# The last group of column transforms issued behind the first layer's first step

## The chip, the cores and the metric

One Trainium2 chip, 8 cores, the same program on each with its own four images. The metric is device time in microseconds of the slowest core. All arithmetic is float32.

## The reference

The input is 32 images of 56x56 pixels with 64 channels. First a 3x3 depthwise convolution without its centre tap plus the image, then one transformer-like block:

```
x = x + afno(ln(x));  x = ln(x);  x = x + galerkin(x);  x = ln(x);  x = x + mlp(x)
afno(x):  xf = rfft2(x)                       # rows, then columns; 29 column frequencies
          o1 = relu(xf @ w1 + b1)             # complex, 16 blocks of 4 channels -> 32 hidden
          o2 = o1 @ w2 + b2                   # complex, 32 -> 4
          out = irfft2(softshrink(o2, 0.01)) + x
```

The change sits in `afno`, between the second half of `rfft2` and the first layer (`w1`).

## The kernel before, in words

A core works on two pairs of images, one pair after the other (`pair_programs`, pair 0 and pair 1). Each engine has a program written out by hand, in order; semaphores join them. Within a pair the order is: transposes of the row spectrum (L940), column transforms (L949), the two layers of `afno`, the inverse transforms, the attention with its linear products, the MLP. During pair 0 GpSimd and VectorE also run the convolution of the next pair.

**Column transforms.** The 29 column frequencies are cut into 8 groups, `KW_JOBS`, of 4, 3, 4, 3, 4, 3, 4, 4. Group g has one PSUM bank, bank g. For each frequency TensorE multiplies a transposed tile of 112 rows with a 112x112 matrix; one such matmul shows as two records, so there are 58 in a pair. A group first waits until the transposed tile was copied to SBUF (`zt_act` for even groups, `zt_dve` for odd ones), and ends with `dh_mm`. Then ScalarE copies the even groups (L1222, `f_act`) and VectorE the odd ones (L1387, `f_dve`) to `f_sb`. Before its first copy of them VectorE adds a correction to one column of bank 0 (L1382), and behind its last one it adds another to the zero frequency of the row spectrum in SBUF (L1391, 56 elements a partition).

**The move.** The 8 groups form four quarters of two groups. When both copies of a quarter n are there, SP issues four SBUF to SBUF transfers (L923), two for each image b, into `f_mov`. They raise `m_in[n][b]`.

**First layer.** There are 8 steps, `STEPS`, one for each quarter and image: (0,0), (0,1), (1,0) and so on. `layer1(step, sub)` issues 8 jobs a step (L970), four in each half `sub`, every one on 32 rows of the array and into bank `l1_bank(step, j)` = (step + j) % 8. A job shows as two records. Step 0 waits for `m_in[0][0]`, and its job j for the copy that emptied bank j. In a later step job j < 7 goes into the bank of job j + 1 of the step before and waits for its relu; job 7 of step 1 goes into bank 0 and waits for relu 0.

**Relus.** ScalarE takes the even jobs (L1233), VectorE the odd ones (L1402), in order, 4 each in a step (`hidden`).

**Second layer.** `layer2(step)` (L983) follows step + 1 of the first layer on TensorE: 8 matmuls (16 records) of full height and 32 columns, into the bank that the first layer leaves free, `l2_bank(step)`. ScalarE copies it out with a bias (`above`, L1242), VectorE cuts it to a band (`band`, L1413) and GpSimd subtracts (L1647). From step 1 on VectorE runs `hidden(step)` and then `band(step - 1)`.

**GpSimd in pair 0.** Ahead of its first L1647 it runs five taps of the next pair's convolution, each a product (L1634) and a sum (L1636), on 128x880 elements.

Of the kernel before, what the change touches and what calls it, by code (L numbers as in the profile page):

```python
# [26 lines left out]
B, H, W, C = 32, 56, 56, 64  # L27
# [17 lines left out]
T2 = 2 * W  # L45
# [6 lines left out]
KW_JOBS = [j for k, n in QUARTERS for j in ((k, 4), (k + 4, n - 4))]  # L52
# [9 lines left out]

def l1_bank(step, j):
    return (step + j) % 8


def l2_bank(step):
    return l1_bank(step + 1, 0)


ST_BANKS = [l1_bank(LAST_STEP, j) for j in range(2, HC)] + [l2_bank(LAST_STEP - 1), l2_bank(LAST_STEP)]
POOL_TAPS_FIRST = 5
UC = FF // P
# [197 lines left out]
def build(nc, x, out, groups, places):  # L271

    ctx = ExitStack()
    with ctx:
# [6 lines left out]
        def sem(name):  # L281
            s = ctx.enter_context(nc.semaphore(name))
            sems.append(s)
            return s
# [33 lines left out]
        tk_tile = tk[:, :].rearrange("p (t c) -> p t c", c=P)  # L318
# [33 lines left out]
        ps = ctx.enter_context(nc.psum_tensor("ps", [P, 8, BANK], F32))  # L352
# [32 lines left out]
        def bank(b, n, parts=P):  # L385

            return ps[0:parts, b, 0:n]

        def quarter(n):

            k, m = QUARTERS[n]
            return slice(k * H, (k + m) * H)
# [9 lines left out]
        def frequencies(g):  # L402

            first, n = KW_JOBS[g]
            return (f_sb.rearrange("p (r k h) -> p k r h", r=2, h=H)[:, first:first + n],
                    bank(g, n * T2).rearrange("p (k r h) -> p k r h", r=2, h=H))

        def norm_values(eng, t, done):

# [28 lines left out]
        def wait_shared(eng, even, odd, job):  # L438

            if job % 2 == 0:  # L440
                eng.wait_ge(even, job // 2 + 1)
            else:
                eng.wait_ge(odd, job // 2 + 1)
# [353 lines left out]
        def pair_programs(pair):  # L797
# [7 lines left out]
            zt_act, zt_dve, f_act, f_dve, relu_act, relu_dve, l1_mm, l2_mm = (sem(f"{n}_{pair}") for n in (  # L805
                "zt_act", "zt_dve", "f_act", "f_dve", "relu_act", "relu_dve", "l1_mm", "l2_mm"))
# [17 lines left out]
            def wait_hid_slot(eng, step):  # L824

                if step >= 2:
                    eng.wait_ge(l2_mm, step - 1)

            def wait_relu(eng, job):

                step, c = divmod(job, HC)
                on_dve = sum(len(chunks) for chunks in RELU_DVE[:step]) + sum(d <= c for d in RELU_DVE[step])
                if c in RELU_DVE[step]:
                    eng.wait_ge(relu_dve, on_dve)
                else:
                    eng.wait_ge(relu_act, job + 1 - on_dve)
# [93 lines left out]
            def pair_tensor(pe):  # L930

                pe.wait_ge(spectrum_copied, NT // 4)
                for g in ZT_ORDER:
                    first, n = KW_JOBS[g]
# [4 lines left out]
                    for i, k in enumerate(range(first, first + n)):  # L939
                        mm = pe.transpose(ps[0:T2, g, i * P:(i + 1) * P], flat[:, k * T2:(k + 1) * T2], eye[:, :])  # L940
# [2 lines left out]

                if pair == 0:
                    pe.wait_ge(kept_in, 16)
                for g, (first, n) in enumerate(KW_JOBS):
                    wait_shared(pe, zt_act, zt_dve, g)
                    for i, k in enumerate(range(first, first + n)):
                        mm = pe.matmul(ps[:, g, i * T2:(i + 1) * T2], tk_tile[0:T2, k, :],  # L949
                                       wt["k_dft_h"][:, :], start=True, stop=True)  # L950
                    mm.then_inc(dh_mm, 1)

                def layer1(step, sub):

                    n, b = STEPS[step]
                    cols = QUARTERS[n][1] * H
                    if sub == 0:
                        pe.wait_ge(m_in[n][b], 32 * (pair + 1))
                    for g in range(ROW_TILES):
                        j = sub * ROW_TILES + g  # L960
                        if step == 0:
                            wait_shared(pe, f_act, f_dve, j)
                        elif j < HC - 1:
                            wait_relu(pe, (step - 1) * HC + j + 1)
                        elif step == 1:
                            wait_relu(pe, 0)
                        else:
                            pe.wait_ge(below_out, shrunk + step - 1)
                        rows = slice(32 * g, 32 * g + 32)
                        pe.matmul(bank(l1_bank(step, j), cols), l1_w[rows, sub * P:(sub + 1) * P], f_mov[rows, b, quarter(n)],  # L970
                                  start=True, stop=True).then_inc(l1_mm, 1)

                def layer2(step, half):

                    cols = QUARTERS[STEPS[step][0]][1] * H
                    if half == 0 and step < LAST_STEP:
                        wait_relu(pe, (step + 1) * HC)
                    for last in (2, 3):
                        wait_relu(pe, step * HC + half * ROW_TILES + last)
                    for q in range(ROW_TILES):  # L980
                        j = half * ROW_TILES + q
                        c = CHUNK_OF[j]
                        mm = pe.matmul(ps[32 * q:32 * q + 32, l2_bank(step), 0:cols],  # L983
                                       wt["w_l2"][:, c * 32:(c + 1) * 32], f_hid[:, step % 2, j, 0:cols],
                                       start=(half == 0), stop=(half == 1))
                    if half == 1:
                        mm.then_inc(l2_mm, 1)
# [18 lines left out]
                for step in range(len(STEPS)):  # L1006
                    for sub in range(2):
                        layer1(step, sub)
                    if step >= 1:
                        for half in range(2):  # L1010
                            layer2(step - 1, half)
# [6 lines left out]
                for part in range(4):  # L1018
# [3 lines left out]
                    for i in range(4):  # L1022
                        for ri, name in enumerate(("k_idft_re", "k_idft_im")):
                            for odd in range(2):
                                k = 8 * part + 2 * i + odd
                                if k < KW:
                                    rows = slice(odd * HS, odd * HS + H)
                                    mm = pe.matmul(ps[:, ST_BANKS[2 * part + odd], i * T2:(i + 1) * T2],  # L1028
                                                   tk_part[rows, k // 2, ri, :], wt[name][rows, :],
                                                   start=(ri == 0), stop=(ri == 1))  # L1030
# [51 lines left out]
                for t in range(NT // 4 + 5):  # L1082
# [4 lines left out]
                    if t >= 5:  # L1087
                        g = t - 5
                        pe.wait_ge(ln2_out, groups_done + g + 1)
                        pe.wait_ge(ones_out, groups_done + g + 1)  # L1090
                        for s in range(4):
                            mm = pe.transpose(ps[:, g, s * T2:(s + 1) * T2], tk_tile[0:T2, 4 * g + s, :],
                                              eye[0:T2, 0:T2])
# [33 lines left out]
                for g in range(NT // 4):  # L1127
                    for s in range(4):
                        mm = pe.matmul(ps[0:T2, g, s * P:(s + 1) * P], x3[:, (4 * g + s) * T2:(4 * g + s + 1) * T2], mix[:, :],
                                       start=True, stop=True)  # L1130
# [54 lines left out]
                for c in range(whole_chunks(final)[-1] + 1, NCH):  # L1185
# [3 lines left out]
                    first, second, _, last = NEXT_GROUPS[c]  # L1189
# [180 lines left out]
            def pair_vector(dve):  # L1370
# [3 lines left out]
                for g in range(1, 8, 2):  # L1374
                    first, n = KW_JOBS[g]
# [6 lines left out]
                dve.tensor_scalar(ps[:, 0, 0:1], ps[:, 0, 0:1], dc_s[:, :], None, ALU.add).then_inc(dc_in, 1)  # L1382


                for g in range(1, 8, 2):
                    dve.wait_ge(dh_mm, steps_done + g + 1)
                    dve.tensor_copy(*frequencies(g)).then_inc(f_dve, 1)  # L1387


                dve.wait_ge(zt_mm, steps_done + 1)  # L1390
# [3 lines left out]
                def hidden(step):  # L1394

                    cols = QUARTERS[STEPS[step][0]][1] * H
                    wait_hid_slot(dve, step)
                    for c in range(HC):
                        if c in RELU_DVE[step]:
                            job = step * HC + c  # L1400
                            dve.wait_ge(l1_mm, job + 1)
                            dve.tensor_scalar(f_hid[:, step % 2, c, 0:cols], bank(l1_bank(step, c), cols),  # L1402
                                              wt["b_l1"][:, CHUNK_OF[c]:CHUNK_OF[c] + 1], 0.0, ALU.add, ALU.max)\
                               .then_inc(relu_dve, 1)

                def band(step):

                    n, b = STEPS[step]
                    first, count = QUARTERS[n]
                    dve.wait_ge(below_out, shrunk + step + 1)  # L1410
                    if step >= 2:
                        dve.wait_ge(spec_out, shrunk + step - 1)
                    dve.tensor_scalar(over[:, step % 2, 0:count * H].rearrange("p (k h) -> p k h", h=H),  # L1413
                                      spec[:, b, first:first + count, 0:H], 0.0, 2 * LAM, ALU.max, ALU.min).then_inc(over_out, 1)
# [17 lines left out]

                for step in range(len(STEPS)):
                    hidden(step)
                    if step >= 1:
                        band(step - 1)
                shrink_last()
# [45 lines left out]
                for t in range(NT // 4 + 2):  # L1483
# [10 lines left out]
                    if t >= 2:  # L1494
                        g = t - 2
# [243 lines left out]
```

## Time and profile before

| | us |
|---|---|
| median of 3 runs | 356.38 (356.19 to 358.18) |
| the profiled execution | 356.74 |
| its span on the slowest core, core 0 | 354.4 |
| spans of all cores | 350.8 to 354.4 |

The span runs from the first to the last instruction of a core; the execution's own time has in addition what lies around it. Rows name an engine (PE TensorE, PEld its weight loads, DVE VectorE, ACT ScalarE, POOL GpSimd, SP or SPq the queue that issues transfers), a line of the kernel, the operand written and those read, the shape and the number of instructions merged. Times are microseconds from the start of the span unless marked ns. A merged row's duration goes from its first start to its last end.

### The profile page before, as it was taken

To read this page: it belongs to the slowest core of one execution; us is meant where nothing else is said; L and a number is where in the kernel's file an instruction comes from. 1 tells how busy PE (TensorE), PEld (TensorE's weight loads), DVE (VectorE), ACT (ScalarE), POOL (GpSimd) and SP (SyncE) were. 2 spreads that over 40 slices of the span, in tenths; PEclk is the share of its full clock that TensorE was granted. 3 is DMA by queue.
4 is the path that set the end of the run, shared out by engine and by line. 5 is a ranking of instruction groups with operands and counts; after the bars stand their busy time and mean duration, and the time that the engine had idled before them with its cause. 6 is when DMAs were issued, how large, how long until landed. Compare 5 with 4: busy or idle time off the path is not lost.

```text
span 354.4 us, 6958 instructions; the slowest of 8 cores (350.8 to 354.4 us)
## 1 busy us (share of the span) xinstructions
PE 329.1 (93%) x2702; PEld 212.5 (60%) x2702; DVE 238.7 (67%) x442; ACT 220.5 (62%) x451; POOL 105.6 (30%) x120
## 2 busy tenths in 40 slices
PE   0999989999989998999999999999997998999993
PEld 0579963469648885434555994349755887444431
DVE  3978477865797958998466458976599968811111
ACT  1188557860588939656645638872379948676660
POOL 2335993369114811333400001330003740100000
PEclk9999999999998999999999999999999999999998
DMA  7841061000000000001010035000000000001011
GB/s 169 272 129 59 4 148 42 0 2 2 2 0 1 4 0 2 0 0 80 0 52 27 2 95 122 0 2 2 2 0 0 4 0 2 0 0 49 31 52 54
DMA packets 4895, 12.48 MB, mean 35 GB/s; under 512 B 896, under 2 KB 3712, under 8 KB 4608
## 3 DMA queue, kind: packets, MB, share of 16 engines
q1 hardware_dynamic: 4864, 12.04, 11.7%
q8 instruction: 22, 0.36, 0.4%
q14 instruction: 9, 0.07, 0.1%
HBM read 5.50 MB, written 3.21 MB: 25 GB/s over the span
## 4 chain that ended last, share of the span: by engine, by line
PE 79%; DVE 11%; ACT 5%; DMA 2%; issue 2%; SPq 0%; DVEq 0%
PE ps L1163 12%; PE ps L1149 12%; PE ps L970 7%; PE ps L983 7%; PE ps L1061 5%; PE ps L1077 4%; PE ps L949 4%; PE ps L1028 3%; PE ps L1040 3%; PE ps L550 2%; PE ps L1068 2%; DMA xin<-in_x_dram 2%; PE ps L1050 2%; DVE tk L1499 2%; PE ps L1002 2%; PE ps L863 2%
## 5 line engine op out<-in xcount | busy, mean ns | idle before, releaser
L1359 ACT ACTIVATE big<-ps,up_b 128x448 f32<-128x448 f32 x112 | 60.6, 649 | 27.9 <-PE ps L1149 27.8
L1149 PE MATMUL ps<-u_sb,up_w 64*128 64x448 f32 x224 | 50.6, 560 | 2.5 <-ACT u_sb L1339 2.1
L1163 PE MATMUL ps<-big,kept_w 128*64 128x448 f32 x224 | 45.6, 546 | 0.0
L1674 POOL TENSOR_SCALAR ostage<-u_sb,second_w,y_b 128x448 f32<-128x448 f32 x14 | 18.8, 1341 | 82.8 <-DVE u_sb L1571 59.1
L1149 PEld LDWEIGHTS ps<-u_sb,up_w 64*128 64x128 f32 x224 | 22.2, 186 | 28.0 <-issue 16.5
L1233 ACT ACTIVATE big<-ps,kept_w 128x392 f32<-128x392 f32 (+1 forms) x64 | 33.1, 602 | 6.9 <-PE ps L970 6.9
L1402 DVE TENSOR_SCALAR big<-ps,kept_w 128x392 f32<-128x392 f32 (+1 forms) x64 | 36.2, 631 | 0.1
L1647 POOL TENSOR_TENSOR sx<-sx,sq 128x392 f32<-128x392 f32 (+1 forms) x14 | 14.6, 1042 | 68.7 <-DVE sq L1413 68.7
L478 DVE SCALAR_TENSOR_TENSOR x<-xin,first_w,x 128x440 f32<-128x440 f32 (+8 forms) x21 | 30.1, 1431 | 0.5
L970 PE MATMUL ps<-parts,l_w 32*128 32x392 f32 (+1 forms) x256 | 29.0, 532 | 1.0 <-DVE big L1402 1.0
L1061 PE MATMUL ps<-kv_w,flat 128*112 128x256 f32 x112 | 29.4, 388 | 0.0
L1163 PEld LDWEIGHTS ps<-big,kept_w 128*64 128x64 f32 x224 | 14.7, 136 | 22.3 <-issue 16.7
L1578 DVE TENSOR_TENSOR ostage<-ps,ostage 128x448 f32<-128x448 f32 x14 | 8.7, 622 | 23.9 <-PE ps L1163 23.7
L983 PE MATMUL ps<-big,kept_w 128*32 128x392 f32 (+1 forms) x256 | 24.7, 509 | 0.0
L1664 POOL TENSOR_TENSOR khat<-big,kv_rstd 112x256 f32<-112x256 f32 x28 | 17.9, 643 | 18.2 <-DVE kv_rstd L1472 16.4
L970 PEld LDWEIGHTS ps<-parts,l_w 32*128 32x128 f32 x256 | 14.4, 183 | 14.4 <-issue 9.9
L1634 POOL TENSOR_SCALAR tap_p<-xin,first_w 128x880 f32<-128x880 f32 (+3 forms) x8 | 19.6, 2456 | 9.7 <-DMA xin<-in_x_dram 9.1
L1571 DVE COPY u_sb<-ps 128x448 f32<-128x448 f32 x12 | 7.5, 622 | 20.9 <-PE ps L1121 20.9
L482 DVE TENSOR_REDUCE ln_sum<-sq 112x8 f32<-112x512 f32 x28 | 18.7, 673 | 2.3 <-ACT sq L643 2.3
L1061 PEld LDWEIGHTS ps<-kv_w,flat 128*112 128x112 f32 x112 | 18.5, 182 | 2.6
L1462 DVE TENSOR_REDUCE kv_sum<-big 112x64 f32<-112x512 f32 x28 | 18.4, 656 | 2.1 <-ACT big L1278 2.1
L550 PE MATMUL ps<-xin,ostage 32*32 32x440 f32 (+1 forms) x288 | 11.4, 688 | 8.9 <-DMA xin<-in_x_dram 8.9
(159 smaller groups left out, 627.7 us busy)
## 6 DMA issues: line engine op xcount, KB each, us to landing
parts<-parts SPq DMA_DIRECT2D x24, 98.0 KB, 2.2
xin<-in_x_dram SPq DMA_DIRECT2D x1, 1568.0 KB, 9.1
big<-in_prep_dram SPq DMA_DIRECT2D x1, 1345.0 KB, 12.5
out_dram<-ostage SPq DMA_DIRECT2D x2, 672.0 KB, 3.0
xin<-in_x_dram SPq DMA_DIRECT2D x1, 896.0 KB, 7.2
parts<-parts SPq DMA_DIRECT2D x8, 112.0 KB, 2.3
out_dram<-ostage SPq DMA_DIRECT2D x2, 448.0 KB, 2.4
out_dram<-ostage SPq DMA_DIRECT2D x4, 224.0 KB, 3.1
```

Of the source, the lines that this page charges most:

```text
L478: dve.scalar_tensor_tensor(to, src, tap_weight(i, row), before, ALU.mult, ALU.add).then_inc(done, 1)
L482: dve.tensor_reduce(ln_sum[0:T2, g * 8:(g + 1) * 8], squares.rearrange("p (n c) -> p n c", c=C), AX_X, ALU.add)\
L970: pe.matmul(bank(l1_bank(step, j), cols), l1_w[rows, sub * P:(sub + 1) * P], f_mov[rows, b, quarter(n)], start=True, stop=True).then_inc(l ...
L983: mm = pe.matmul(ps[32 * q:32 * q + 32, l2_bank(step), 0:cols], wt["w_l2"][:, c * 32:(c + 1) * 32], f_hid[:, step % 2, j, 0:cols], start=( ...
L1061: mm = pe.matmul(ps[0:T2, held, s * 2 * P:(s + 1) * 2 * P], x3[:, at:at + T2], kv_w[:, :], start=True, stop=True)
L1149: pe.matmul(bank(banks[job], CH), up_w[rows, u * P:(u + 1) * P], u_sb[rows, c % U_SLOTS, :], start=True, stop=True).then_inc(up_mm, 1)
L1163: mm = pe.matmul(ps[b * C:(b + 1) * C, down_banks[c], 0:CH], wt["w_down"][:, u * C:(u + 1) * C], m_hid[:, c % 2, 2 * u + b, :], start=(u = ...
L1233: act.activation(f_hid[:, step % 2, c, 0:cols], bank(l1_bank(step, c), cols), ACT.Relu, bias=wt["b_l1"][:, CHUNK_OF[c]:CHUNK_OF[c] + 1]).t ...
L1359: act.activation(m_hid[:, c % 2, j, :], bank(banks[job], CH), ACT.Gelu, bias=up_b[:, j // 2:j // 2 + 1]).then_inc(gelu_out, 1)
L1402: dve.tensor_scalar(f_hid[:, step % 2, c, 0:cols], bank(l1_bank(step, c), cols), wt["b_l1"][:, CHUNK_OF[c]:CHUNK_OF[c] + 1], 0.0, ALU.add, ...
L1634: pool.tensor_scalar(product, src, tap_weight(t, rows[0]), None, ALU.mult).then_inc(next_tap, 1)
L1674: pool.tensor_scalar(ostage[:, c * CH:(c + 1) * CH], u_sb[:, c % U_SLOTS, :], col["n3_g"], y_b[:, :], ALU.mult, ALU.add).then_inc(res_out, 1)
```

## The change

The last group of the column transforms, number 7 (`LATE`), is no longer issued with the others. TensorE issues groups 0 to 6, then all eight jobs of step 0, then waits for relu 0 and issues group 7 into bank 0, from which relu 0 has read. Job 7 of step 0 goes into bank 7, in which no transform stood, and waits only for the copy of the transposed tile that was there. Job 7 of step 1, in bank 0, waits for the copy of group 7 instead of relu 0. VectorE makes that copy behind its four relus of step 0 instead of behind copy 5. ScalarE's program is the same, SP's too.

```diff
+LATE = 7
+
+def dh_bank(g):
+    return l1_bank(0, 0) if g == LATE else g
...
-                    bank(g, n * T2).rearrange("p (k r h) -> p k r h", r=2, h=H))
+                    bank(dh_bank(g), n * T2).rearrange("p (k r h) -> p k r h", r=2, h=H))
...
-                for g, (first, n) in enumerate(KW_JOBS):
+                def column_transform(g):
+
+                    first, n = KW_JOBS[g]
                     wait_shared(pe, zt_act, zt_dve, g)
                     for i, k in enumerate(range(first, first + n)):
-                        mm = pe.matmul(ps[:, g, i * T2:(i + 1) * T2], tk_tile[0:T2, k, :],
+                        mm = pe.matmul(ps[:, dh_bank(g), i * T2:(i + 1) * T2], tk_tile[0:T2, k, :],
                                        wt["k_dft_h"][:, :], start=True, stop=True)
                     mm.then_inc(dh_mm, 1)
+
+                for g in range(LATE):
+                    column_transform(g)
...
-                        if step == 0:
+                        if step == 0 and j == LATE:
+                            wait_shared(pe, zt_act, zt_dve, LATE)
+                        elif step == 0:
                             wait_shared(pe, f_act, f_dve, j)
                         elif j < HC - 1:
                             wait_relu(pe, (step - 1) * HC + j + 1)
                         elif step == 1:
-                            wait_relu(pe, 0)
+                            wait_shared(pe, f_act, f_dve, LATE)
...
                     for sub in range(2):
                         layer1(step, sub)
+                    if step == 0:
+                        wait_relu(pe, 0)
+                        column_transform(LATE)
...
-                for g in range(1, 8, 2):
+                def frequency_copy(g):
+
                     dve.wait_ge(dh_mm, steps_done + g + 1)
                     dve.tensor_copy(*frequencies(g)).then_inc(f_dve, 1)
+
+                for g in range(1, LATE, 2):
+                    frequency_copy(g)
...
                     hidden(step)
+                    if step == 0:
+                        frequency_copy(LATE)
                     if step >= 1:
                         band(step - 1)
```

## Rows read from the trace of the kernel before

**Rows 1.** The view of the cores: span and mean granted TensorE clock.
```profile
core 0: 354.4 us, clock 0.993
...
core 3: 352.4 us, clock 0.993
```

**Rows 2.** The page, part 1: busy us (share of the span) x instructions.
```profile
PE 329.1 (93%) x2702; PEld 212.5 (60%) x2702; DVE 238.7 (67%) x442; ACT 220.5 (62%) x451; POOL 105.6 (30%) x120
```

**Rows 3.** The chain of waits, core 0, 36 to 58: start, duration, what.
```profile
41.21 6.48 PE ps L949 x58
...
47.71 0.62 DVE parts L1387
48.33 1.25 DVE flat L1391
...
50.26 2.44 PE ps L970 x16
```

**Rows 4.** The timeline, core 0, 38 to 47.5: start, duration, engine, instruction, [idle before].
```profile
44.91 2.48 POOL L1634 TENSOR_SCALAR tap_p<-xin,first_w 128x880 f32<-128x880 f32 x1
...
45.92 0.51 DVE L1387 COPY parts<-ps 128x336 f32<-128x336 f32 x1 [1.05 <-PE ps L949]
46.81 0.55 ACT L1222 ACTIVATE parts<-ps 128x448 f32<-128x448 f32 x1 [1.02 <-PE ps L949]
```

**Rows 5.** The timeline, core 0, 47.5 to 55, the first pair.
```profile
47.47 2.06 POOL L1636 TENSOR_TENSOR x<-x,tap_p 128x880 f32<-128x880 f32 x1
...
47.60 1.71 PE L970 MATMUL ps<-parts,l_w 32*128 32x392 f32 x16
...
48.25 1.33 DVE L1391 TENSOR_SCALAR flat<-flat,dc_b 128x56 f32<-128x56 f32 x1
48.56 2.02 ACT L1233 ACTIVATE big<-ps,kept_w 128x392 f32<-128x392 f32 x4 [1.20 <-PE ps L970]
49.50 4.35 DVE L1402 TENSOR_SCALAR big<-ps,kept_w 128x392 f32<-128x392 f32 x8
49.63 2.48 POOL L1634 TENSOR_SCALAR tap_p<-xin,first_w 128x880 f32<-128x880 f32 x1
...
52.20 2.08 POOL L1636 TENSOR_TENSOR x<-x,tap_p 128x880 f32<-128x880 f32 x1
...
52.62 1.52 PE L983 MATMUL ps<-big,kept_w 128*32 128x392 f32 x16
...
54.84 0.56 DVE L1413 TENSOR_SCALAR sq<-sx 128x392 f32<-128x392 f32 x1 [0.99 <-ACT sx L1242]
```

**Rows 6.** The timeline, core 0, 201 to 219, the second pair.
```profile
211.93 4.21 PE L970 MATMUL ps<-parts,l_w 32*128 32x392 f32 x32
...
212.94 4.36 DVE L1402 TENSOR_SCALAR big<-ps,kept_w 128x392 f32<-128x392 f32 x8
...
216.07 1.52 PE L983 MATMUL ps<-big,kept_w 128*32 128x392 f32 x16
```

**Rows 7.** The timeline, 44 to 55: two rows of core 4, then core 1.
```profile
46.95 2.48 POOL L1634 TENSOR_SCALAR tap_p<-xin,first_w 128x880 f32<-128x880 f32 x1
...
47.87 0.25 DVE L1391 TENSOR_SCALAR flat<-flat,dc_b 128x56 f32<-128x56 f32 x1
...
45.92 2.06 POOL L1636 TENSOR_TENSOR x<-x,tap_p 128x880 f32<-128x880 f32 x1
```

**Rows 8.** The timeline of SP's queue, core 0, around 44 and 52.
```profile
43.93 0.99 SPq L923 DMA_DIRECT2D parts<-parts  x1
...
51.45 1.19 SPq L923 DMA_DIRECT2D parts<-parts  x2
```

**Rows 9.** Line L923, core 0, 43 to 44.2: the first two transfers.
```profile
DMA to landing us min/median/max: 2.4/2.5/2.6
```

**Rows 10.** The timeline, core 0, 60 to 67: VectorE's four relus of one step.
```profile
61.54 2.22 DVE L1402 TENSOR_SCALAR big<-ps,kept_w 128x392 f32<-128x392 f32 x4
```

**Rows 11.** Line L949, core 0: ns min/median/max, first and last start, form.
```profile
L949 PE MATMUL ps<-kept_w,tk x116: 262/275/275, 41.0 to 211.7; 112*128 112x112 f32 x116
```

## The prediction

> **What bounds the kernel now.** I began with the cores: core 0 is the longest, 354.4 us, and the profiled execution took 356.74 us, so 2.34 us lie around its span [rows 1]. Everything below is worked out on core 0. The busy shares come next: TensorE is busy for 93% of the span, the next engine for 67% [rows 2]. So an edit pays only where TensorE stands still or where it is relieved of work. The chain of waits around the edit shows such a place in the first image pair [rows 3]. The column transforms run for 6.48 us without a gap, then the chain leaves TensorE: VectorE's copy of the last group, 0.62 us, then its correction of the zero frequency (L1391), 1.25 us, and only then a first-layer job again at 50.26. After that the chain is TensorE, step after step.
>
> The timeline says why [rows 5]. The eight jobs of step 0 start at 47.60 and keep TensorE for 1.71 us. VectorE's first relu follows at 49.50, because L1391 lasted 1.33 us. It was waiting, not working: GpSimd's L1636 ran from 47.47 for 2.06 us, that is to 49.53, and L1391 ended at 49.58. The same kind of instruction takes 0.25 us where no L1636 stands in its way [rows 7]. In the second pair GpSimd has no such work here, and VectorE's relus begin 212.94 − 211.93 = 1.01 us behind the start of step 0 [rows 6]; in the first pair it was 1.90 us, so 0.89 us went to that wait.
>
> What ends the first stretch is the first matmul of the second layer (L983), which needs step 1's jobs done. Its distance from the start of step 0 is the sum I use: 216.07 − 211.93 = 4.14 us in the second pair. It splits into 1.01 us to the first relu on VectorE, 2.22 us for four relus on VectorE (the same four in a steady step) [rows 10], and the remaining 0.91 us from the last relu through jobs 6 and 7 of step 1. For the first pair this gives 49.50 + 2.22 + 0.91 = 52.63, where the trace has 52.62 [rows 5]. So in both pairs this short stretch belongs to VectorE's relus, not to TensorE.
>
> **The change, part by part.**
>
> *Seven groups before step 0 instead of eight.* 58 matmul records take 6.48 us. The last group has 4 transforms of the 29, so 8 records: 8 × 6.48 / 58 = 0.89 us. Step 0 may start at 47.60 − 0.89 = 46.71 and 211.93 − 0.89 = 211.04. It also needs its operands. The second of the two transfers was issued at 43.93 and the slower of the two landed 2.6 us after its issue: 46.53, 0.18 us ahead [rows 8, 9]. Job 6 needs ScalarE's copy of group 6, which starts at 46.81 and lasts some 0.55 us (to 47.36) [rows 4]; job 6 comes in the second half of the 1.71 us, so not before about 47.5. Both covers are thin, each with 0.15 us or so left; if one is gone the price is its lateness. Job 7 now waits only for the old copy out of its bank, finished long before.
>
> *The group behind step 0.* It waits for ScalarE's relu of job 0. That relu starts 48.56 − 47.60 = 0.96 us behind step 0 and takes about 0.6: 48.27. TensorE is through with step 0 at 46.71 + 1.71 = 48.42, so nothing is lost. The group then costs 0.89 us and what two more changes of the array's form cost, which no row shows by itself: its operands fill 112 rows, the first layer's 32. I counted from the end of step 0's last matmul, so an array that has to be empty at the first change is in the sum. I bound the rest at 0 from below, since nothing is added but the order, and at 0.3 us from above, about the whole length of one transform record, 0.275 us [rows 11], which follow one another every 0.11 us. Before step 0 the same change stands in the trace: the chain lets the last transform end at 47.69, so it starts near 47.41, and the first layer starts at 47.60, 0.08 later than the next transform would have. I take 0.1. TensorE would be back at 48.42 + 0.89 + 0.1 = 49.41 and, undisturbed, at the second layer by 49.41 + 1.63 = 51.04 (51.24 with the 0.3). Before, the same place was idle in the first pair, from 49.31 to 50.26: that is the cover the moved work goes into.
>
> *The copy moved behind VectorE's relus.* VectorE's order is now copies 1, 3, 5, then L1391, relus 1, 3, 5, 7, then the copy of the last group, then step 1's relus. Copy 5 ends at 45.92 + 0.51 = 46.43 [rows 4]. At that time GpSimd is in L1634 (44.91 for 2.48), beside which core 4 shows L1391 running in its plain 0.25 us [rows 7]. It should end by 46.7. The first relu starts at 46.71 + 1.01 = 47.72. Four relus end at 49.94. The copy (0.62 us alone; the next instruction starts 0.54 behind it) adds 0.54. Job 7 of step 1 now waits for that copy where it used to wait for relu 0, long done. I keep 0.91 us behind it, although one job is left rather than two. The second layer starts 1.01 + 2.22 + 0.54 + 0.91 = 4.68 us behind step 0. This is 51.39 in the first pair, later than TensorE's own 51.04 by 0.35, which also covers the upper bound of the array's change of form. Against 52.62 this saves 1.23 us. In the second pair 211.04 + 4.68 = 215.72, against 216.07: 0.35 us.
>
> *Queued behind the copy.* Step 1's relus on VectorE end 0.54 us later in relation to step 0, and so does the second layer, so their distance is as before. SP issues the last quarter's four transfers when both copies are there. SP is busy with twelve earlier issues until about 51.4 (the row at 51.45 is the thirteenth and fourteenth) [rows 8]; the copy is there at 50.5. In the second pair the shape is the same, and these operands are wanted only by steps 6 and 7. They cost nothing. VectorE's band (L1413) moves from 54.84 to about 53.6, into GpSimd's L1636 of 52.20 to 54.28 [rows 5]. If it is held like L1391, it ends at 54.33 instead of 54.16; VectorE has about 0.3 us to spare in each 3.1 us step, so nothing.
>
> *Sum.* 1.23 + 0.35 = 1.58 us. From there on the chain is TensorE's and shifts whole. 356.74 − 1.58 = 355.16 us for the execution profiled. It stands 0.36 above the median of 356.38; I keep the profiled one as base and put the 0.36 into the range.
>
> **A rule against it.** Core 4's L1391 took 0.25 us within an L1634 of 2.48 us, and core 0's was held to the end of an L1636: the one instruction of GpSimd holds VectorE up, the other does not [rows 5, 7]. The Trainium skill, page "SBUF — State Buffer", section "Who interferes with whom", says that a VectorE tensor_scalar from SBUF to SBUF in the two-port mode contends with any GpSimd instruction and that whichever issues first keeps the ports to its end. This trace agrees for L1636 (1.33 us) and not for L1634 (0.25 us). By the rule, the earlier L1391 would stand behind L1634 until 47.39, still ahead of 47.72, and the sum would be the same; what it raises is the chance of the first rival.
>
> **The rivals.**
>
> *A: L1391 is held as long as before (slower).* Released at 47.39, GpSimd could start its L1636 at 47.47 ahead of the waiting L1391, which then ends at 49.58 again. Relus start at 49.50, the copy still comes behind them: 49.50 + 2.22 + 0.54 + 0.91 = 53.17, 0.55 later than now. With the second pair's 0.35 gained: 356.74 + 0.20 = 356.9 us. The change turns from gain to loss if L1391 ends later than 47.72 + 1.58 = 49.3. Against it: at 49.53 the waiting L1391 did slip in between two GpSimd instructions, the next starting at 49.63. Chance 0.10.
>
> *B: another phase of GpSimd.* The cores run with other phases. On core 1 an L1636 stands from 45.92 to 47.98 [rows 7], just where L1391 would go. A core whose L1391 is caught by an L1636 that began right before it is released 2.06 us later; on core 0 that is 48.5 instead of 47.72, 0.8 us. The slowest core decides, so one caught core near the top is enough: 355.16 + 0.8 = 356.0 us. Core 3, at 352.4, was not held before and can gain only 0.35 twice: it stays below core 0's 352.8. Chance 0.17.
>
> *C: the copy is not on the path.* If VectorE fits it in, or the last job alone needs less than 0.91 us, both pairs gain up to 0.54 more: 355.16 − 1.08 = 354.1 us. For it: only one job is left behind the copy. Against: four relus and a copy must run in order on one engine. Chance 0.08.
>
> *D: no change.* A late transfer or a late copy of group 6 takes back the 0.89 us ahead of step 0, and what is left is lost elsewhere: 356.4 us. The 0.18 us of room speak for it a little. Chance 0.05.
>
> **Numbers.** My forecast has 0.60. The range goes from 354.1 (C; the forecast less its median offset, 354.8, is inside) to 356.9 (A), which leaves out less than 2 in 10. One per cent, about what a measurement can tell here, is 3.6 us; no case reaches it either way. What is left for something that I have not seen: faster by over 1% 0.03, within 1% 0.94, slower by over 1% 0.03.
>
> **What the changed profile would show.** Right: step 0 starts 0.9 us earlier against the first column transform in both pairs; the eight late records follow step 0 without a wait; L1391 takes about 0.25 us on core 0 and the relus follow step 0 by 1.0 us; TensorE waits for VectorE's copy ahead of job 7 of step 1; the second layer follows step 0 by 4.7 us in both pairs. Wrong: an L1391 of over 1 us, a wait for a transfer ahead of step 0, a wait for relu 0 ahead of the late group, or a second layer less than 4.4 or more than 5.0 us behind step 0.

## The result and the profile after

| | before | changed |
|---|---|---|
| median, us | 356.43 (20 runs) | 355.48 (20 runs) |
| the profiled execution, us | 356.74 | 355.90 |
| its slowest core, us | core 0, 354.4 | core 4, 353.6 |

The ratio of the changed kernel to the one before is 0.9965, 95% interval [0.9952, 0.9977]: 1.25 us less, 0.8 to 1.7. Runs in which one die was disturbed are left out of the ratio. Timed again beside two experiments, the change gave 0.9953 [0.993, 0.9977].

The profiled execution has another slowest core than before. This is the view of its cores (span and mean granted clock).

```profile
core 0: 350.4 us, clock 0.999
...
core 4: 353.6 us, clock 0.991
...
core 6: 350.7 us, clock 0.997
```

The longest core of one run and the longest of another differ in more than the change, so I compare stretches of single cores. The chain of waits of core 4, 36 to 58, answers to [rows 3]:

```profile
41.98 5.57 PE ps L958 x50
47.55 1.56 PE ps L984 x16
49.11 1.11 PE ps L958 x8
50.22 1.99 PE ps L984 x16
52.21 1.45 PE ps L997 x16
```

VectorE's links are gone. 50 records of transforms (L958) stand ahead of step 0 (L984) and 8 behind it; the chain does not leave TensorE any more. In the third and fourth row it is longer than it need be: 1.11 us where eight records in the middle of the others take 0.89, and 1.99 us where a step's block later takes 1.63. The timeline of core 4, 45 to 55, which answers to [rows 5], shows what the 1.99 us are.

```profile
47.12 0.24 DVE L1412 TENSOR_SCALAR flat<-flat,dc_b 128x56 f32<-128x56 f32 x1
...
47.48 1.63 PE L984 MATMUL ps<-parts,l_w 32*128 32x392 f32 x16
...
48.48 2.23 DVE L1423 TENSOR_SCALAR big<-ps,kept_w 128x392 f32<-128x392 f32 x4 [1.12 <-PE ps L984]
...
49.08 1.15 PE L958 MATMUL ps<-kept_w,tk 112*128 112x112 f32 x8
...
50.15 2.06 PE L984 MATMUL ps<-parts,l_w 32*128 32x392 f32 x16
...
50.62 0.61 DVE L1405 COPY parts<-ps 128x448 f32<-128x448 f32 x1
...
51.29 0.29 PEld L984 LDWEIGHTS ps<-parts,l_w 32*128 32x128 f32 x2 [0.17 <-DVE parts L1405]
52.14 0.16 PEld L997 LDWEIGHTS ps<-big,kept_w 128*32 128x32 f32 x8 [0.56 <-ACT big L1250]
```

L1412 is the correction that was L1391, L1423 the relus, L1405 the copies. VectorE's relus start 1.00 us behind step 0, the late copy comes behind the four of them and ends at 51.23, and the weights of step 1's last job load at 51.29, released by that copy. The second layer (L997) starts at 52.14, 4.66 us behind step 0. The second pair has the same distance, 214.20 − 209.54 = 4.66 (TensorE's rows of core 4, 209 to 215):

```profile
209.54 1.63 PE L984 MATMUL ps<-parts,l_w 32*128 32x392 f32 x16
...
214.20 1.20 PE L997 MATMUL ps<-big,kept_w 128*32 128x392 f32 x12
```

The stretch from the first column transform to the first second-layer matmul repeats to 0.01 us on cores without a hold of L1391 by GpSimd, so I read it from each core's timeline, eight cores a kernel:

| from transforms to second layer, us | first pair | second pair |
|---|---|---|
| before | 10.70 on five cores, 11.44 to 11.58 on cores 0, 5, 6 | 10.70 |
| changed | 10.33 on seven cores, 10.54 on core 6 | 10.33 |

So each pair is 0.37 us shorter, and a held core gains up to another 0.74 to 0.88 in the first. Over the eight cores of the two profiles this makes 1.02 us on average: 0.37 twice, 0.31 for the holds before ((0.88 + 0.87 + 0.74) / 8), less 0.03 for the one core that is still late.

### The profile page after: what moved, and what is told of

Its sections match the earlier page's. It is cut to its first block, busy times and chain, and to the rows that moved or that the text cites. A ratio compares the mean times of both kernels' runs of the same rounds, so it can differ in the third digit from the quotient of the medians.

```text
span 353.6 us, 6960 instructions; the slowest of 8 cores (350.4 to 353.6 us)
## 1 busy us (share of the span) xinstructions
PE 328.6 (93%) x2702; PEld 211.9 (60%) x2702; DVE 238.7 (68%) x442; ACT 220.9 (62%) x451; POOL 105.0 (30%) x120
## 4 chain that ended last, share of the span: by engine, by line
PE 80%; DVE 11%; ACT 3%; DMA 2%; issue 2%; SPq 0%; DVEq 0%
PE ps L1180 12%; PE ps L1166 12%; PE ps L984 8%; PE ps L997 7%; PE ps L1078 5%; PE ps L958 4%; PE ps L1094 4%; PE ps L1045 3%; PE ps L557 3%; PE ps L1057 3%; PE ps L1085 2%; DMA xin<-in_x_dram 2%; PE ps L1067 2%; DVE tk L1522 2%; PE ps L1016 2%; PE ps L870 2%
## 5 line engine op out<-in xcount | busy, mean ns | idle before, releaser
L1423 DVE TENSOR_SCALAR big<-ps,kept_w 128x392 f32<-128x392 f32 (+1 forms) x64 | 36.4, 632 | 2.2 <-PE ps L984 2.2
L984 PE MATMUL ps<-parts,l_w 32*128 32x392 f32 (+1 forms) x256 | 28.1, 530 | 0.0
L997 PE MATMUL ps<-big,kept_w 128*32 128x392 f32 (+1 forms) x256 | 24.7, 509 | 0.0
L1657 POOL TENSOR_SCALAR tap_p<-xin,first_w 128x880 f32<-128x880 f32 (+3 forms) x8 | 19.6, 2455 | 10.8 <-DMA xin<-in_x_dram 10.2
L984 PEld LDWEIGHTS ps<-parts,l_w 32*128 32x128 f32 x256 | 13.6, 183 | 12.2 <-issue 7.7
```

Of the source, the lines that this page charges most:

```text
L1657: pool.tensor_scalar(product, src, tap_weight(t, rows[0]), None, ALU.mult).then_inc(next_tap, 1)
```

## The experiments

Times of slowest cores scatter by more than the terms under test. The mean of the eight cores' spans scatters less, so the table has it too, over the runs that the ratio uses, with its standard error. The kernels of one set were timed together, beside the same runs of the kernel before; the two sets ran on different chips. The mean is over 21 and 23 runs of before, 11 or 12 of the others, and only 6, 6 and 5 of the late copy on ScalarE, the early copy and both moves. The two columns on the right are the stretch from transforms to second layer in the profiled run, in us.

| set, kernel | ratio [95%] | mean core span, us | first pair | second pair |
|---|---|---|---|---|
| 1, before | | 353.36 ± 0.07 | | |
| 1, L1391 ahead of copy 7 | 0.9947 [0.9922, 0.9971] | 352.79 ± 0.10 | 10.70 | 10.70 |
| 1, change, L1391 at step 6 | 0.9938 [0.9908, 0.9968] | 351.91 ± 0.11 | 10.33 | 10.33 |
| 1, change, late copy on ScalarE | 0.988 [0.9843, 0.9916] | 351.18 ± 0.06 | 9.98 (three cores 10.20 to 10.36) | 9.98 |
| 1, change, an early copy of others | 0.9874 [0.9842, 0.9907] | 351.21 ± 0.07 | 9.94 | 9.94 |
| 2, before | | 353.26 ± 0.07 | | |
| 2, change again | 0.9953 [0.993, 0.9977] | 351.94 ± 0.08 | 10.33 (one core 10.36) | 10.33 |
| 2, both moves | 0.9935 [0.9911, 0.9959] | 351.49 ± 0.11 | 9.98 (one core 10.15) | 9.98 |
| 2, L1391 ahead of copy 7 again | 0.9975 [0.995, 1.0] | 352.63 ± 0.07 | 10.70 | 10.70 |

**L1391 alone.** Nothing of the change but its side effect:

```diff
                 for g in range(1, 8, 2):
+                    if g == 7:
+                        dve.wait_ge(zt_mm, steps_done + 1)
+                        dve.tensor_scalar(zw[:, 0, :, 0], ..., dc_b[:, :], None, ALU.add).then_inc(zw_ready, 1)
                     dve.wait_ge(dh_mm, steps_done + g + 1)
...
-                dve.wait_ge(zt_mm, steps_done + 1)
-                dve.tensor_scalar(zw[:, 0, :, 0], ..., dc_b[:, :], None, ALU.add).then_inc(zw_ready, 1)
```

> The kernel before with one thing moved: VectorE's correction of the zero frequency (L1391) runs behind copy 5 instead of behind copy 7. No transform is moved. Theory 1 (the gain has two parts, the shorter way of 0.35 us in each pair and the hold of L1391 by GpSimd that stood on the way in the first pair): only the second part is gained. The second layer follows step 0 by 4.14 us in both pairs on all cores, where before it was 5.02 on the three held cores; the slowest core decides, so 0.3 to 0.9 us, ratio 0.9975 to 0.999. Rival (all of the gain came from L1391's new place): the whole gain, ratio 0.9965.

Every core had 10.70 us in both pairs, also where L1391 was held long. The timeline of core 7 (46 to 53; here it is L1388, the copies L1390, GpSimd's sum L1637):

```profile
46.69 2.07 POOL L1637 TENSOR_TENSOR x<-x,tap_p 128x880 f32<-128x880 f32 x1
47.11 1.71 DVE L1388 TENSOR_SCALAR flat<-flat,dc_b 128x56 f32<-128x56 f32 x1
...
48.36 4.21 PE L970 MATMUL ps<-parts,l_w 32*128 32x392 f32 x32
48.73 0.61 DVE L1390 COPY parts<-ps 128x448 f32<-128x448 f32 x1
...
49.36 3.83 DVE L1403 TENSOR_SCALAR big<-ps,kept_w 128x392 f32<-128x392 f32 x7
```

The correction waits 1.5 us and is still done at 48.82; the relus start at 49.36, 1.00 us behind step 0, as on a core without a hold. The ratio of this first run, 0.9947 [0.9922, 0.9971], speaks against theory 1, which had 0.9975 at the lowest; the rival's 0.9965 lies inside. The stretches say the opposite, hence the second run. (Its expectation says that the first interval holds both theories. It does not quite.)

> The kernel before with L1391 moved ahead of copy 7, a second time, because the first interval (0.9922 to 0.9971) holds both theories. Theory 1 (only a held core gains, and only in the first pair): 10.70 us from the transforms to the second layer in both pairs on all cores, ratio 0.9975 to 0.9995, behind the change run beside it. Rival (L1391's place is the whole gain): the same ratio as the change.

0.9975 against 0.9953 for the change beside it. The two intervals overlap, and the ratios alone would not settle it. The profiles and the mean core spans do. The stretch is 10.70 us in both pairs here and 10.33 in the changed kernel. L1391's place brings 353.26 − 352.63 = 0.63 us in mean core span in set 2 and 0.57 in set 1, the whole change 1.32. What is between them, 352.63 − 351.94 = 0.69 ± 0.11, is the 0.37 of each pair. The rival, that L1391's new place was the whole gain, falls.

**The change without L1391 near it.** The correction moved on to step 6 of the same loop:

```diff
-                dve.wait_ge(zt_mm, steps_done + 1)
-                dve.tensor_scalar(zw[:, 0, :, 0], ..., dc_b[:, :], None, ALU.add).then_inc(zw_ready, 1)
...
                     if step == 0:
                         frequency_copy(LATE)
+                    if step == 6:
+                        dve.wait_ge(zt_mm, steps_done + 1)
+                        dve.tensor_scalar(zw[:, 0, :, 0], ..., dc_b[:, :], None, ALU.add).then_inc(zw_ready, 1)
```

> The change, with L1391 moved on to step 6, where neither GpSimd nor the chain wants anything of VectorE. Theory 1: in the changed kernel L1391 is off the path already but for a core that is caught for over 1 us (core 6 of the profiled run, 1.67 us, 0.2 us late), so the distance from step 0 to the second layer is 4.66 us in both pairs on all cores and the time is that of the change within 0.2 us, ratio 0.996 to 0.9965. Rival (L1391's hold still decides the slowest core): another 0.3 us or more, ratio under 0.9955.

10.33 us on all cores. The ratio, 0.9938, is below what I had written, on the rival's side, but its interval holds both: all four ratios of this set came out low. In mean core span this kernel stands 1.45 ± 0.13 us under its own before, the change 1.32 ± 0.11 under its own. So what L1391 still costs after the change is at most some tenths of a us; in the change's first profile it is 0.2 us on one core of eight.

**The late copy on ScalarE.**

```diff
 # ScalarE
                     hidden(step)
+                    if step == 0:
+                        act.wait_ge(dh_mm, steps_done + LATE + 1)
+                        act.activation(*frequencies(LATE), ACT.Copy).then_inc(f_dve, 1)
 # VectorE
-                    if step == 0:
-                        frequency_copy(LATE)
```

> The change, with the copy of the last group made by ScalarE behind its four relus of step 0 instead of by VectorE. ScalarE's four take 2.02 us against VectorE's 2.23 and start 0.04 earlier. Theory 1 (this copy is what step 1's job 7 waits for): the copy ends some 0.25 us earlier, the second layer follows step 0 by 4.4 to 4.45 us instead of 4.66 in both pairs, 0.45 us in all, ratio 0.995 to 0.9955. Rival (TensorE's own work ends the stretch, 1.6 + 1.1 + 1.6 us and a change of form on top): 4.66 stays, ratio 0.9965.

It gained more than either theory said, 0.34 us of the distance to the second layer in each pair. The timeline of core 4, 46 to 53 (L1278 is the copy):

```profile
47.34 1.63 PE L984 MATMUL ps<-parts,l_w 32*128 32x392 f32 x16
...
48.94 1.15 PE L958 MATMUL ps<-kept_w,tk 112*128 112x112 f32 x8
50.02 1.09 PEld L984 LDWEIGHTS ps<-parts,l_w 32*128 32x128 f32 x16
50.02 1.72 PE L984 MATMUL ps<-parts,l_w 32*128 32x392 f32 x16
50.20 0.56 ACT L1278 ACTIVATE parts<-ps 128x448 f32<-128x448 f32 x1
...
51.66 0.16 PEld L997 LDWEIGHTS ps<-big,kept_w 128*32 128x32 f32 x8 [0.56 <-ACT big L1250]
```

The copy starts at 50.20, not at 50.45 as I had added it up: ScalarE's relus follow one another every 0.5 us, so the fourth leaves room after 1.9. It ends at 50.76, 3.42 us behind the start of step 0, against 3.75 in the changed kernel, and step 1 now runs almost without a gap: 51.66 − 50.02 = 1.64 us. The second layer follows by 4.32. So the wait for the late copy is nearly gone, and TensorE's own work ends the stretch. The ratio 0.988 is more than this accounts for: it stands for 4.3 us, the mean core span fell by 2.18. It comes from six runs, and what the slowest cores gained beyond the mean is open.

In this kernel the first pair also showed the thin cover ahead of step 0. Core 6, timeline 44 to 48:

```profile
46.95 0.97 PEld L984 LDWEIGHTS ps<-parts,l_w 32*128 32x128 f32 x16 [0.40 <-DMA parts<-parts]
```

There the second transfer's issue took 1.40 us (0.99 on core 0 before), and the two landed 2.7 to 3.0 us after their issue. Step 0 came 0.29 us late; on cores 2 and 7 it was 0.22 and 0.09. Core 7 lost another 0.30 us to GpSimd: L1415 (L1391 before) began 0.09 us behind a sum, lasted 2.02 us, and the relus began 1.49 us behind step 0.

**Without the wait for the late copy.** The copy of the last group is left out. In its place VectorE copies columns of group 5 before its relus:

```diff
 # TensorE
                             wait_shared(pe, f_act, f_dve, j)
+                            if j == 5:
+                                wait_shared(pe, f_act, f_dve, LATE)
...
                         elif step == 1:
-                            wait_shared(pe, f_act, f_dve, LATE)
+                            wait_relu(pe, 0)
 # VectorE
+                to, src = frequencies(LATE)[0], frequencies(5)[1]
+                dve.tensor_copy(to[:, 0:3], src[:, 0:3])
+                dve.tensor_copy(to[:, 3:4], src[:, 0:1]).then_inc(f_dve, 1)
...
-                    if step == 0:
-                        frequency_copy(LATE)
```

> The change, but the copy of the last group is left out, and in its place VectorE copies columns of group 5 ahead of its relus, so the last group's frequencies are not the reference's; step 1's job 7 waits for relu 0 as in the kernel before, and job 5 of step 0 for the early copy. It shows what the wait for the late copy costs. Theory 1: the second layer follows step 0 by TensorE's own time, 1.60 + 1.07 + 1.63 = 4.30 us, 0.36 less than 4.66 in each pair, ratio 0.9945. If the relus still paced the way (theory 1 with the copy's 0.54 us taken off) it would be 4.14. Rival (the wait is covered anyway): 4.66 stays.

4.27 us behind step 0 in the first pair and 4.27 or 4.28 in the second. That is 0.39 less than 4.66: the price of the copy on VectorE. It is not 4.14, so with the copy away the relus don't pace the stretch; TensorE does. Its parts in the timeline of core 0 (46 to 52; L986 is the first layer, L999 the second):

```profile
46.99 1.63 PE L986 MATMUL ps<-parts,l_w 32*128 32x392 f32 x16
...
48.59 1.15 PE L958 MATMUL ps<-kept_w,tk 112*128 112x112 f32 x8
...
49.66 1.60 PE L986 MATMUL ps<-parts,l_w 32*128 32x392 f32 x16
...
51.26 1.20 PE L999 MATMUL ps<-big,kept_w 128*32 128x392 f32 x12
```

1.60 + 1.07 + 1.60 = 4.27 from start to start, with no gap. The eight transform records cost 1.07 us here and 0.89 within the run of transforms: 0.18 us more. I put it down to the change of the array's form there and back, the only thing known to be different; no run changes the form alone. The ratio, 0.9874, is again far below the 0.9945 expected, while the mean core span is 0.71 ± 0.13 us under that of the change with L1391 at step 6 in the same set, where two times 0.39 was due.

**Both moves together**, beside the unaltered change.

> The change with both moves: the copy of the last group made by ScalarE behind its relus, and L1391 moved on to step 6. Theory 1: from the transforms to the second layer 9.98 us in both pairs on all cores, 0.71 less than an unheld core of the kernel before and 0.35 less than the change, in each pair; in time 0.7 us less than the change and 1.4 to 2.3 less than before: ratio 0.993 to 0.996. The room ahead of step 0 is thin, so in the first pair a core may start step 0 by 0.1 to 0.3 us late, for a transfer. Rival (the slowest core is decided by its start and by dips of the granted clock, about 1 us each, and hides 0.7 us): no difference to the change that can be told.

> The change itself, unaltered, beside the two others of this call so that the three share the runs of the kernel before. Theory 1: transforms to second layer 10.33 us in both pairs (10.69 before, 11.58 on a held core), ratio as measured already, 0.995 to 0.998.

The stretch was 9.98 us as expected, but for core 0's first pair, 10.15, which waited for a transfer. Mean core span 351.49 ± 0.11 against the change's 351.94 ± 0.08: 0.45 less where 0.7 was due. The ratios, 0.9935 and 0.9953, don't tell the two apart, as the rival said of the slowest core's time. The late copy on ScalarE alone had 0.988 in set 1, where the unaltered change was not run; there it is 0.73 ± 0.13 us in mean core span under the change with L1391 at step 6, with 0.7 due. Both kernels with the copy on ScalarE are faster than before by their intervals; that they beat the change is shown by the traces, 0.35 us a pair, and by the means, not by the ratios.

## Why the prediction was right, and where not

**Room ahead of step 0.** Predicted 0.89 us earlier. From first transform to step 0 there were 6.56 us, now 5.66: 0.90. No core of the changed profile waited for a transfer; three cores of one experiment and one of another did, by up to 0.29 us. The 0.18 us that I read as cover was real and as thin as it looked.

**The late group.** Right that relu 0 doesn't hold it: it starts as step 0 is through. TensorE was back 2.67 us behind step 0; I had 2.70. The parts differ more than the sum: I had 1.71 for step 0, 0.89 for the transforms and 0.1 for the change of form, the rows have 1.60 and 1.07 from start to start. The transforms start at 49.08, ahead of the modelled end of step 0's matmuls (47.48 + 1.63 = 49.11), so the empty array that I had counted in does not show. Against the 0.89 the late group costs 0.18 more, within my bounds and under the wait for the copy.

**The late copy.** 1.01 + 2.22 + 0.54 + 0.91 = 4.68 predicted, 4.66 found, in both pairs; the 0.91 us behind VectorE's last work are the same with one job left as with two (51.23 to 52.14). Here rival C was mis-sized: I gave it 0.54 us a pair, the experiment without the wait gave 0.39, for TensorE then ends the stretch. I had TensorE's own time in hand (0.35 behind the copy) and did not use it for C.

**The hold of L1391.** The prediction has L1391 run beside L1634 in its plain 0.25 us, and core 0 clear of any hold. Neither is so in general: L1634 lets it through only up to some 1.5 us from its own start. In the profiled run of the changed kernel four cores were held by an L1636 (L1659 now): core 0 (L1412 took 0.94 us, not 0.25), 2, 5 (1.23) and 6 (1.67). Core 7 was held by an L1634 (L1657 now). An L1391 of over 1 us was one of my own signs of being wrong, and two cores showed it. These are the rows of core 7, of two timelines put together, GpSimd's and VectorE's:

```profile
44.47 2.48 POOL L1657 TENSOR_SCALAR tap_p<-xin,first_w 128x880 f32<-128x880 f32 x1
...
46.16 0.84 DVE L1412 TENSOR_SCALAR flat<-flat,dc_b 128x56 f32<-128x56 f32 x1
```

It did no harm, as it was done at 47.00, before the first relu was due, and the same holds for cores 0, 2 and 5. What did harm was core 6 (rows of its timeline, 44 to 52):

```profile
45.71 2.06 POOL L1659 TENSOR_TENSOR x<-x,tap_p 128x880 f32<-128x880 f32 x1
...
46.15 1.67 DVE L1412 TENSOR_SCALAR flat<-flat,dc_b 128x56 f32<-128x56 f32 x1
46.51 1.63 PE L984 MATMUL ps<-parts,l_w 32*128 32x392 f32 x16
47.74 2.21 DVE L1423 TENSOR_SCALAR big<-ps,kept_w 128x392 f32<-128x392 f32 x4
```

The relus start 1.23 us behind step 0 instead of 1.00, and the second layer 4.88 instead of 4.66. This is rival B's mechanism, at 0.2 us and on a core that was not the slowest. The worst case found of it is core 7 of the kernel with the late copy on ScalarE, relus 0.49 us late. Rival A did not happen once: in all 32 holds of the seven profiles with L1391 near this place it ended 0.04 to 0.06 us behind the GpSimd instruction that stood in its way, and never waited for a second one.

**The sum.** 1.58 us predicted, 1.25 measured. The 0.35 (measured 0.37) and the mechanism were right; the mis-sized term is the hold, a loss that strikes some cores in some executions, taken at its worst. I counted its 0.89 us in full, since the profiled execution had its slowest core held. Averaged over the eight cores of that profile it is 0.31 us. The two experiments with L1391 alone say 0.57 and 0.63 in mean core span, but not all of that need be the hold: the mean granted clock was higher there than in their runs of before (0.9968 against 0.9959 and 0.9957). A dip of the clock, described below, costs 1.0 us and takes 0.0048 off a core's mean clock (3.4 us at half of 353), so by an estimate some 0.2 us of either difference goes with the clock. The two pairs' 0.37 are shown; how the other 0.5 us of the measured 1.25 (0.8 to 1.7) divide between the hold and the scatter of the slowest core is open. That the time forecast, 355.16 us, came within 0.32 of the median 355.48 owes something to luck: the profiled execution I started from stands 0.31 above the median of before, and from that median it would have been 354.85.

**Nothing behind it.** The last quarter's transfers, the band and the relus of step 1 cost nothing, as said: from the first pair's second layer to the second pair's transforms a core without a dip of the clock has 151.7 us before and after. The band was not even held as I had allowed for. Core 4 of the changed kernel, 52 to 56 (L1434 is the band, L1659 the sum):

```profile
53.12 2.07 POOL L1659 TENSOR_TENSOR x<-x,tap_p 128x880 f32<-128x880 f32 x1
...
54.35 0.56 DVE L1434 TENSOR_SCALAR sq<-sx 128x392 f32<-128x392 f32 x1 [0.97 <-ACT sx L1259]
```

## What to carry to other kernels

Work moved off the front of a stretch and into a stall can bring at most its own length, here 0.89 us a pair, and the instruction that goes with it (here a copy behind four relus) can take over as the bound: the copy's 0.39 us a pair was more than the 0.37 that the whole move gained. Put such a copy on the engine that gets through first. When a profile's slowest core carries a stall that others don't, count it by how often it strikes, and judge a change of this size by per-core stretches and by the mean of the cores.

## What the runs showed of the hardware

**When GpSimd holds VectorE.** L1391 reads and writes SBUF, 56 elements a partition. This counts its instances in the first pair of seven profiles. Against GpSimd's sum of two tensors (2.06 us) it was held to the end of it in all 22 cases in which it started up to 1.77 us into it, among them one at 0.09 us (held 2.02). Against GpSimd's product (2.48 us) it ran in 0.24 to 0.36 us when it started 0.68 to 1.50 us into it (18 cases), and was held to its end when it started from 1.54 to 2.26 us into it (ten cases). The Trainium skill, page "SBUF — State Buffer", section "Who interferes with whom", has VectorE's two-port instructions and any GpSimd instruction shut each other out for a whole instruction. The sum agrees; the product only from about 1.5 us after its start, so for that instruction the measurement differs. Not every SBUF to SBUF instruction of VectorE is held by the sum, either: in nine profiles the band (128x392) started and ended within one 18 times, 0.85 to 1.41 us into it, and took its plain 0.56 us each time. What sets the band apart from L1391 no run shows.

**A dip of the granted clock costs a core 1.0 us.** The 151.7 us between the pairs are 152.6 to 152.8 on 13 of the 72 cores of the nine profiles. Each of the 13 was at the lower clock for 3.4 us around 106 us; no core with 151.7 was so between its pairs. Stretches of core 0 before (us, busy time of each engine, then granted clock):

```profile
104.00:106.00 2.00, 1.47 (x8) 0.97 (x8) 2.00 (x5) 1.82 (x6) 0.53 (x1) 1.00 0.00 0
106.00:108.00 2.00, 1.19 (x5) 1.11 (x6) 1.93 (x6) 1.12 (x5) 0.75 (x3) 0.68 0.00 0
108.00:110.00 2.00, 2.00 (x8) 1.53 (x7) 1.63 (x3) 1.61 (x4) 1.05 (x2) 0.50 0.00 0
110.00:112.00 2.00, 2.00 (x12) 1.70 (x11) 0.82 (x2) 1.69 (x4) 1.17 (x2) 0.96 0.00 0
```

TensorE stood still for part of the time up to 108, the clock went to 1.2 GHz for 3.4 us from 106.7 on, and it was back at 2.4 after TensorE had been busy throughout. Core 1 had such gaps in the same place and kept its clock:

```profile
104.00:106.00 2.00, 1.05 (x8) 0.60 (x7) 1.97 (x5) 1.78 (x5) 1.16 (x2) 1.00 0.00 0
106.00:108.00 2.00, 1.64 (x12) 1.15 (x11) 1.97 (x5) 1.75 (x4) 1.16 (x2) 1.00 0.00 0
```

This dip is nearly as large as the whole change. With the start of the transforms (40.6 to 41.8 us in the two profiles of before and changed) and the stretch behind the second pair (137.0 to 139.4), it is why the slowest cores of two single profiles could not be compared; why it strikes one core and not another is open.
